# One table for states and sums: a four-layer graph network whose last layer gathers from the sums and scatters into them

## The chip, the cores and the metric

The kernel runs on one core of a Trainium2 chip. TensorE (PE in the profile) multiplies matrices, VectorE (DVE) and ScalarE (ACT) work element by element, GpSimd (POOL) issues here the indirect DMAs, which gather rows from a table in DRAM or scatter rows into it by a list of row numbers, and SyncE (SP) issues the plain DMAs. The engines run side by side and wait for each other through semaphores. The metric is the device time of one execution, in microseconds (us).

## The reference

100,000 nodes with 16 features each, and 50,000 edges from `src` to `dst`, sorted by `dst`. Four layers follow each other. Each normalises the state, cuts it at zero, computes something over the edges and adds it to the state:

```python
for layer in (L0, L1, L2, L3):
    h = jnp.maximum(_layernorm(x, axis=-1), 0.0)
    x = x + layer(h)

# L0: two attention layers over the edges and a projection
# L1: two relational layers; in each
out = x @ root + bias
for r in range(8):                      # edges of relation r, mean over each node
    out = out + (segment_sum(x[src] * mask_r, dst) / clip(cnt_r, 1)) @ W[r]

# L2
f = B + x * (1.0 - x / K) * (x / C - 1.0)                     # the node's own part
msg = edge_vals[:, None] * xi * xj / (D + E_ * xi + H * xj)   # xi = x[src], xj = x[dst]
f = f + segment_sum(msg, src)                                 # added up at the SOURCE

# L3
e = concatenate([h[src] @ Ws.T, he @ Ws.T, h[dst] @ Ws.T], axis=1) @ Wa.T
h_out = segment_sum(einsum('ei,eio->eo', h[src], W_rel[rel_type]) * e, dst)
```

## The kernel before

Everything is fp32. Edges lie in 128 partitions of T = 392 columns; one edge column is 128 edges, and one indirect DMA moves one column (128 rows of 16 numbers). Nodes are kept twice. The dense form has 100,000 nodes as 125 partitions of C = 800 columns (`XD`). The slot form has for each partition SLOTS = 400 columns (`X`), which belong to the destinations of the edges of that partition. A node with edges lives in its slot, the others in the dense part. A table in DRAM has ROWS = 1200 rows for each of 128 partitions: 400 slots and then 800 dense ones. `idx2` holds the row of the source of each edge, and `home_i` the place of each slot in the final output.

The work is a sequence of stages (`nc.Block()`), with a barrier between any two. These matter here, with their times in the profiled execution:

- 3493 to 4520, first half of layer 1 (`relation_pass("r1", ...)`, L1726). POOL gathers 392 columns (L1781); DVE expands each sub-block of 8 columns by relation, PE lifts and multiplies. SP also stores zeros into both tables `acc[0]` and `acc[1]`: two stores of 320 KB in each of 30 node steps (L1805).
- 4520 to 5428, second half of layer 1 (names `r_`). POOL gathers 392 columns (L2092) into a ring of 6 pieces of QN = 40 columns. PE lifts sub-blocks of 4 columns (L2124), waiting before a piece for its 40 columns. Around that run 30 node steps of 40 columns, in the order two dense ones and one of slots (`order`, `columns(n)`, `state(n)`). In a step DVE adds PE's products to the state (L2232 to L2238), normalises it (`ln_front`, `ln_back`, L414 to L425), and SP stores the rows to the table `t_mix` (L2110).
- 5428 to 6735, layer 2 (names `l_`, L2270 on). POOL gathers AHEAD = 80 columns from `t_mix` (L2302), and then loops over 392 columns: a scatter-add of column s (L2316) and the gather of column s + 80. Scatters alternate between two tables, so that column s waits for the landing of column s-2. Sums are made at the source, and sources may repeat in a column: for each sub-block of ES = 8 columns, DVE compares the sources within a column (`l_alike`), makes the messages (L2417 to L2422) and a list `l_uniq` of rows in which a repeated source stands once; PE adds up equal sources (L2357) and ACT copies the result (L2369). Between the sub-blocks DVE adds the node's own part to the state, `own(n)`, for which SP loads `t_mix` back, 30 times 320 KB. DVE waits for the gathers of 40 columns at once, ten times.
- 6735 to 6933, a stage between (names `d_`, L2433 on). For 15 windows of 80 columns SP loads both tables (L2456), DVE adds them to the state (L2482, L2483), normalises it, SP stores it to `t_last` (L2464), and for slots DVE makes `v_dst`, the destination's part of the last layer's score.
- 6933 to 8093, last layer. SP stores the dense state to `fin` (L2556). POOL gathers 392 columns from `t_last` (L2539). DVE makes a one-hot of the edge types (L2609); PE multiplies it with the relations' weights, 16 products and 16 weight loads for each sub-block of 8 columns (L2580); DVE multiplies with the gathered rows (L2626), adds up over a piece with scans (L2635) and adds the sums to the slots' state (L2638). POOL then scatters that piece's 40 columns into `fin` (L2549). A copy from `fin` to the output ends the program.

POOL's two helpers keep its queue of DMAs short: `paced` lets column s go when the batch of 8 columns two batches earlier has landed; `all_landed` waits for all batches of a range of columns.

The loop of layer 2 on POOL:

```python
for s in range(T):
    r = s % 2
    if s % ES == 0:
        hold(pool, uniq_ok, s // ES + 1)
        hold(pool, rows_ok, s // ES + 1)
    if s >= 2:
        pool.wait_ge(scat[r], 16 * (s // 2))
    pool.indirect_dma_start(acc[r], ..., rows[:, (s // ES) % RR, s % ES, :], None, compute_op=ALU.add
                            ).then_inc(scat[r], 16)
    if s + AHEAD < T:
        gather(s + AHEAD)
```

## Time and profile before

| | us |
|---|---|
| median of 3 runs | 8152.44 (8133.22 to 8157.42) |
| profiled execution | 8120.19 |
| its span in the trace | 8118.4 |
| mean granted clock of TensorE | 0.609 |
| POOL busy | 4266.3 (53%) |
| DVE busy | 3659.3 (45%) |
| PE busy | 3171.1 (39%) |
| ACT busy | 1170.9 (14%) |

Times of rows count from the start of the span. A row of a timeline gives the start, the duration, the engine, the line of the kernel, the operation with out<-in, and in brackets the engine's idle time before it with what ended it. The DMA engines together are lightly loaded (43 GB/s over the span); what counts is which engine waits in which stage, so rows are read by stage.

### The profile page before, as it was taken

What the parts mean: (1) busy time and instruction counts of PE and PEld (TensorE: products, weight loads), DVE (VectorE), ACT (ScalarE), POOL (GpSimd) and SP (SyncE); (2) the same over time, 40 slices, a digit from 0 to 9 for tenths busy, and PEclk for the clock granted to TensorE, in tenths of its full rate; (3) what the DMA queues carried; (4) which work ended last, traced back from release to release, by engine and by line L of the source; (5) the groups of instructions that cost most, each with busy time, mean ns of one, the idle gap of its engine ahead of it and who ended that gap; (6) DMA issues with size and microseconds to landing.
All of it is one profiled execution on the core that took longest, in us unless ns stands there. A gap on an engine that the chain in (4) does not pass through costs nothing. (4 is left out here: it accounts for less than half of the span.)

```text
span 8118.4 us, 44641 instructions
## 1 busy us (share of the span) xinstructions
PE 3171.1 (39%) x13056; PEld 2436.8 (30%) x13056; DVE 3659.3 (45%) x8866; ACT 1170.9 (14%) x1912; POOL 4266.3 (53%) x3949
## 2 busy tenths in 40 slices
PE   5799999721245114510177213531111110111331
PEld 3587655420134113410166202431101110110221
DVE  8533699730266226740044204783424217312464
ACT  0344555410022013300011000100000000000000
POOL 5544455557500755057600574127888881677555
PEclk9765899855566555555566556665555555555666
DMA  1111222201000212110122101122222223210111
GB/s 35 32 46 46 62 67 67 69 8 9 9 14 28 51 25 59 60 20 14 21 89 97 43 17 40 58 72 34 47 26 49 23 15 127 75 19 18 34 44 52
DMA packets 283353, 350.10 MB, mean 43 GB/s; under 512 B 133518, under 2 KB 204432, under 8 KB 281970
## 3 DMA queue, kind: packets, MB, share of 16 engines
q1 hardware_dynamic: 112158, 295.24, 10.9%
q0 software_dynamic: 169376, 41.40, 6.3%
q10 hardware_dynamic: 1576, 10.60, 0.5%
q8 instruction: 105, 1.72, 0.1%
q14 instruction: 138, 1.13, 0.0%
HBM read 231.06 MB, written 122.29 MB: 44 GB/s over the span
## 5 line engine op out<-in xcount | busy, mean ns | idle before, releaser
L2092 POOL DMA_INDIRECT r_ring<-t_rel,idx x392 | 386.4, 986 | 728.9 <-POOLq L118 504.6
L1451 POOL DMA_INDIRECT g_ring<-t_gat,idx x392 | 400.1, 1021 | 648.5 <-POOLq L118 459.4
L2316 POOL DMA_INDIRECT acc<-l_rows,l_uniq x392 | 630.3, 1608 | 125.3 <-issue 114.4
L2302 POOL DMA_INDIRECT l_ring<-t_mix,idx x392 | 423.4, 1080 | 412.5 <-POOLq L118 293.4
L502 POOL DMA_INDIRECT pay<-in_x,gidx x392 | 440.5, 1124 | 375.4 <-DVE a_act_t L587 276.5
L1781 POOL DMA_INDIRECT r_ring<-t_rel,idx x392 | 398.9, 1018 | 403.2 <-POOLq L118 278.8
L2580 PE MATMUL ps_l<-w_rel,l_pick 128*128 128x256 f32 x784 | 260.3, 504 | 828.6 <-DVE l_pick L2609 765.5
L2539 POOL DMA_INDIRECT l_ring<-t_last,idx x392 | 397.8, 1015 | 330.0 <-ACTq L2534 207.0
L2357 PE MATMUL ps_l<-l_msg,l_alike 128*128 128x16 f32 x784 | 176.2, 375 | 988.3 <-DVE l_msg L2422 910.6
L774 POOL DMA_INDIRECT t_sort<-pay,c_pos x392 | 386.5, 986 | 312.8 <-DVE c_pos L840 211.6
L866 PE MATMUL ps_c<-plane,c_hit 128*128 128x400 f32 x1568 | 544.2, 500 | 2.3 <-ACT c_hit L792 2.3
L2549 POOL DMA_INDIRECT fin<-X,home_i x393 | 396.9, 1010 | 241.4 <-DVE X L2638 122.0
L2357 PEld LDWEIGHTS ps_l<-l_msg,l_alike 128*128 128x128 f32 x784 | 171.0, 330 | 993.5 <-DVE l_msg L2422 915.6
L2580 PEld LDWEIGHTS ps_l<-w_rel,l_pick 128*128 128x128 f32 x784 | 200.6, 263 | 888.0 <-DVE l_pick L2609 780.5
L1112 POOL DMA_INDIRECT ring<-t_gat,src_i x336 | 342.5, 1019 | 152.7 <-issue 104.3
L2626 DVE TENSOR_TENSOR l_wide<-ps_l,l_ring 128x2048 f32<-128x2048 f32 x49 | 112.3, 2291 | 601.6 <-DMA acc<-l_rows,l_uniq 478.0
L866 PEld LDWEIGHTS ps_c<-plane,c_hit 128*128 128x128 f32 x1568 | 296.6, 190 | 210.8 <-ACT c_hit L792 2.7
L2012 DVE TENSOR_TENSOR r_row<-rb_row,r_ps 128x1280 f32<-128x1280 f32 x30 | 44.6, 1487 | 694.6 <-DMA pay<-in_x,gidx 371.8
L653 PEld LDWEIGHTS ps_a<-w_ext,a_act_t 96*128 96x128 f32 x1600 | 308.2, 274 | 64.5 <-DVE a_row L578 33.6
L635 PE MATMUL ps_a<-a_norm_t,w_dense 128*96 128x256 f32 x800 | 322.3, 545 | 3.9 <-issue 3.9
L653 PE MATMUL ps_a<-w_ext,a_act_t 96*128 96x34 f32 x1600 | 287.4, 338 | 35.7 <-DVE a_row L578 30.9
L1840 PE MATMUL r_ps<-rel_w,r_msg_t 128*128 128x32 f32 x784 | 178.6, 402 | 237.4 <-issue 236.4
(528 smaller groups left out, 8209.7 us busy)
## 6 DMA issues: line engine op xcount, KB each, us to landing
c_rows_d<-row_dst SPq DMA_DIRECT2D x98, 256.0 KB
l_keys<-row_at SPq DMA_DIRECT2D x49, 512.0 KB
l_typs<-row_typ SPq DMA_DIRECT2D x49, 512.0 KB
g_hs<-t_gat SPq DMA_DIRECT2D x30, 660.0 KB
acc<-r_zero SPq DMA_DIRECT2D x60, 320.0 KB
t_rel<-r_row SPq DMA_DIRECT2D x30, 640.0 KB
r_hs<-t_rel SPq DMA_DIRECT2D x30, 640.0 KB
d_gain<-acc SPq DMA_DIRECT2D x30, 640.0 KB
```

The lines of the kernel that those rows point to most:

```text
L502: pool.indirect_dma_start(pay[:, s, 8:PAY], None, x, bass.IndirectOffsetOnAxis(gidx[:, s:s + 1], 0)).then_inc(gat_in[s // BATCH], 16)
L653: last = mm(ps_o[:, node // 8, node % 8], act_t[:, u, P * m:P * (m + 1)], w2_ext[:], start=True, stop=True)
L774: pool.indirect_dma_start(t_sort, bass.IndirectOffsetOnAxis(pos[:, e:e + 1], 0), pay[:, e, :], None).then_inc(sent, 16)
L866: last = mm(ps[:, bank:bank + LO], hit[:, b, j, P * s:P * (s + 1)], plane[:, b, LO * j:LO * (j + 1)], start=(j == 0), stop=(j == 1))
L1451: pool.indirect_dma_start(ring[:, s % (NR * QN), :], None, t_gat2, bass.IndirectOffsetOnAxis(idx2[:, s:s + 1], 0)).then_inc(gat_in[s // BA ...
L1781: pool.indirect_dma_start(ring[:, s % (NR * QN), :], None, table, bass.IndirectOffsetOnAxis(idx2[:, s:s + 1], 0)).then_inc(gat_in[s // BAT ...
L2092: pool.indirect_dma_start(ring[:, s % (NR * QN), :], None, t_rel2, bass.IndirectOffsetOnAxis(idx2[:, s:s + 1], 0)).then_inc(gat_in[s // BA ...
L2302: pool.indirect_dma_start(ring[:, s, :], None, t_mix, bass.IndirectOffsetOnAxis(idx2[:, s:s + 1], 0)).then_inc(gat_in[s // BATCH], 16)
L2316: pool.indirect_dma_start(acc[r], bass.IndirectOffsetOnAxis(uniq[:, s:s + 1], 0), rows[:, (s // ES) % RR, s % ES, :], None, compute_op=ALU.add
L2539: pool.indirect_dma_start(ring[:, s, :], None, t_last, bass.IndirectOffsetOnAxis(idx2[:, s:s + 1], 0)).then_inc(gat_in[s // BATCH], 16)
L2549: pool.indirect_dma_start(fin, bass.IndirectOffsetOnAxis(home_i[:, s:s + 1], 0), X[:, s, :], None).then_inc(sent[s // BATCH], 16)
L2580: last = mm(ps[:, at:at + 256], pick[:, e % 2, s], w_rel[:].rearrange("p i o -> p (i o)"), start=True, stop=True)
```

## The change

There is one table, `acc`, in place of `acc[0]`, `acc[1]`, `t_last` and `fin`. All slots stand first in it (DENSE = 128 * 400 rows), then all dense nodes in the output's order, and row numbers follow that. In every stage `columns_of` splits its ranges accordingly.

- First half of layer 1: the stores of zeros go (one for the spare rows stays); DVE waits for its own 8 columns before it expands them, not for the piece's 40.
- Second half of layer 1: PE waits for 8 columns before each second sub-block. The node's own part of layer 2 is now done here, at the end of each node step, and SP stores the state with it to `acc`.
- Layer 2: the scatter-adds go into the states in `acc`; each waits for the landing of the one before it. AHEAD is 16. DVE waits for 8 columns at a time. `own(n)` and its loads are gone.
- The stage between is removed.
- Last layer: POOL gathers states, not normalised rows, from `acc`. SP loads the slots' states from `acc` into `X` in 5 parts; DVE normalises these and makes `v_dst` at the start of the stage, and normalises each piece of gathered rows, in two parts around the scans of the piece before (`edge_front`, `edge_back`), with the root on ACT. POOL scatters the slots into `acc` when all gathers and the 5 loads have landed. The output is copied from `acc`.

```diff
     def columns_of(table, lo, n):
-        return table[0:P * ROWS].rearrange("(p r) f -> p r f", r=ROWS)[:, lo:lo + n, :]
+        if lo < SLOTS:
+            return table[0:DENSE].rearrange("(p r) f -> p r f", r=SLOTS)[:, lo:lo + n, :]
+        return table[DENSE:P * ROWS].rearrange("(p c) f -> p c f", c=C)[:, lo - SLOTS:lo - SLOTS + n, :]
...
-                                for a in acc:
-                                    sp.dma_start(columns_of(a, QN * n, QN), zero[:].rearrange("p (q f) -> p q f", f=FEAT)
-                                                 ).then_inc(zeroed, 16)
...
-                                all_landed(dve, gat_in, QN * i, QN * i + w)
+                            all_landed(dve, gat_in, c0, c0 + ES)
...
                         sp.dma_start(columns_of(t_mix, columns(n), QN), row[:, n % 2]).then_inc(out_s[n % 2], 16)
+                        hold(sp, own_ok, n + 1)
+                        sp.dma_start(columns_of(acc, columns(n), QN), state(n)).then_inc(own_out, 16)
...
-                        if s == 0:
-                            all_landed(pe, gat_in, QN * i, QN * i + widths[i])
+                        if s % 2 == 0:
+                            all_landed(pe, gat_in, QN * i + ES * s, QN * i + ES * (s + 2))
...
-                        ln_back(step, row[:, n % 2], t).then_inc(row_ok, 1)
+                        h, xc = row[:, n % 2], state(n)
+                        ln_back(step, h, t).then_inc(row_ok, 1)
                         dve.wait_ge(row_ok, n + 1)
+                        step.link(v.tensor_scalar(grow[:], h, -1.0 / 5.0, 1.0, ALU.mult, ALU.add))
+                        step.link(v.tensor_tensor(grow[:], grow[:], h, ALU.mult))
+                        step.link(v.scalar_tensor_tensor(grow[:], h, -1.0, grow[:], ALU.add, ALU.mult))
+                        v.scalar_tensor_tensor(xc, grow[:], 0.1, xc, ALU.add, ALU.add).then_inc(own_ok, 1)
...
-            AHEAD = 2 * QN
+            AHEAD = 2 * ES
...
-                        if s >= 2:
-                            pool.wait_ge(scat[r], 16 * (s // 2))
-                        pool.indirect_dma_start(acc[r], bass.IndirectOffsetOnAxis(uniq[:, s:s + 1], 0),
+                        if s:
+                            pool.wait_ge(scat, 16 * s)
+                        pool.indirect_dma_start(acc, bass.IndirectOffsetOnAxis(uniq[:, s:s + 1], 0),
...
-                        if e % (QN // ES) == 0:
-                            i = e // (QN // ES)
-                            all_landed(dve, gat_in, QN * i, QN * i + widths[i])
+                        all_landed(dve, gat_in, ES * e, ES * (e + 1))
...
-                        for n in own_at.get(e, []):
-                            own(n)
...
-                        pool.indirect_dma_start(ring[:, s, :], None, t_last,
+                        pool.indirect_dma_start(ring[:, s, :], None, acc,
...
-                    pool.wait_ge(dense_out, 16)
+                    all_landed(pool, gat_in, 0, T)
+                    for k in range(NW):
+                        pool.wait_ge(x_in[k], 16)
...
-                        pool.indirect_dma_start(fin, bass.IndirectOffsetOnAxis(home_i[:, s:s + 1], 0),
+                        pool.indirect_dma_start(acc, bass.IndirectOffsetOnAxis(home_i[:, s:s + 1], 0),
...
-                    sp.dma_start(fin[0:NP].rearrange("(p c) f -> p c f", c=C), XD[:]).then_inc(dense_out, 16)
+                    for k in range(NW):
+                        sp.dma_start(X[:, WQ * k:WQ * (k + 1)], columns_of(acc, WQ * k, WQ)).then_inc(x_in[k], 16)
...
+                    hold(pe, vdst_ok, 1)
...
+                    front(0)
+                    for k in range(NW):
+                        if k + 1 < NW:
+                            front(k + 1)
+                        part = t[k % 2]
+                        step.link(v.scalar_tensor_tensor(dot[:], part["cent"], 0.0, bcast(c_row[:, 2:3, :], [P, WQ, FEAT]),
+                                                         ALU.max, ALU.mult))
+                        to = v_dst[:, WQ * k:WQ * (k + 1)]
+                        step.link(v.tensor_reduce(to, dot[:], AX_X, ALU.add))
+                        hold(dve, root_ok, k + 1)
+                        step.link(v.reciprocal(part["root"], part["root"]))
+                        step.link(v.tensor_tensor(to, to, part["root"], ALU.mult))
+                    dve.sem_inc(vdst_ok, 1)
...
+                    def edge_front(i):
+                        w = widths[i]
+                        all_landed(dve, gat_in, QN * i, QN * i + w)
+                        part = {"sum": te["sum"][:, 0:w], "var": te["var"][:, 0:w], "cent": te["cent"][:, 0:w],
+                                "sq": te["sq"][:, 0:w]}
+                        ln_front(step, ring[:, QN * i:QN * i + w], part).then_inc(var_ok, 1)
+
+                    def edge_back(i):
+                        w = widths[i]
+                        hold(dve, root_ok, NW + i + 1)
+                        part = {"root": te["root"][:, 0:w], "cent": te["cent"][:, 0:w]}
+                        step.link(ln_back(step, h_edge[:, 0:w], part))
...
                     for i in range(NE):
                         b, w = i % 2, widths[i]
-                        all_landed(dve, gat_in, QN * i, QN * i + w)
+                        edge_back(i)
...
+                        if i + 1 < NE:
+                            edge_front(i + 1)
```

On POOL, at the start of layer 2's loop, a row is one indirect DMA; names in brackets are semaphores by their first owner (`a_gat_in34` and `a_gat_in31` here stand for the rows and the list). Before:

```order
L2302 DMA l_ring<-t_mix,idx 128x16 [waits s_wts] x8
L2316 DMA acc<-l_rows,l_uniq 153728x16 [waits a_gat_in34,a_gat_in31]
L2302 DMA l_ring<-t_mix,idx 128x16
L2316 DMA acc<-l_rows,l_uniq 153728x16
L2302 DMA l_ring<-t_mix,idx 128x16
L2316 DMA acc<-l_rows,l_uniq 153728x16 [waits a_gat_in27]
```

The same place after, where `a_gat_in31` is the scatters' own semaphore:

```order
L2307 DMA l_ring<-t_mix,idx 128x16 x16
L2320 DMA acc<-l_rows,l_uniq 153728x16 [waits a_gat_in30,a_gat_in27]
L2307 DMA l_ring<-t_mix,idx 128x16
L2320 DMA acc<-l_rows,l_uniq 153728x16 [waits a_gat_in31]
L2307 DMA l_ring<-t_mix,idx 128x16
```

The first wait for a scatter stood at the third one, and stands now at the second.

On DVE, at the end of a node step in the second half of layer 1 (`ln_back` is L424, L425 before and L426, L427 after). Before:

```order
L2207 TENSOR_REDUCE r_Y<-r_chosen 128x64
L424 RECIPROCAL r_ln_small<-r_ln_small 128x40
L425 SCALAR_TENSOR_TENSOR r_row<-r_ln_cent,r_ln_small 128x640
L2232 TENSOR_TENSOR XD<-XD,rb_row 128x640
L2235 TENSOR_TENSOR XD<-XD,r_ps 128x640
```

After:

```order
L2211 TENSOR_REDUCE r_Y<-r_chosen 128x64
L426 RECIPROCAL r_ln_small<-r_ln_small 128x40
L427 SCALAR_TENSOR_TENSOR r_row<-r_ln_cent,r_ln_small 128x640
L2252 TENSOR_SCALAR r_grow<-r_row 128x640
L2253 TENSOR_TENSOR r_grow<-r_grow,r_row 128x640
L2254 SCALAR_TENSOR_TENSOR r_grow<-r_row,r_grow 128x640
L2255 SCALAR_TENSOR_TENSOR XD<-r_grow,XD 128x640
L2236 TENSOR_TENSOR XD<-XD,rb_row 128x640
L2239 TENSOR_TENSOR XD<-XD,r_ps 128x640
```

Four operations of 640 elements in a partition stand between the normalised rows and the next step's sum.

On DVE, at the end of a piece in the last layer. Before:

```order
L2631 TENSOR_TENSOR l_Y<-l_mrow,l_u 128x128
L2635 SCALAR_TENSOR_TENSOR l_Y<-same,l_Y 128x40 x16
L2638 TENSOR_TENSOR X<-X,l_Y 128x640
L2639 COPY_PREDICATED l_kept<-head_mask,l_Y 128x640
L2643 COPY l_Y<-l_Y 128x16
L2609 TENSOR_SCALAR l_pick<-l_typs,lane 128x1024
```

After (`l3e_` are the buffers of the edge normalisation):

```order
L2582 TENSOR_TENSOR l_Y<-l_mrow,l_u 128x128
L416 TENSOR_REDUCE l3e_ln_small<-l_ring 128x40
L417 SCALAR_TENSOR_TENSOR l3e_ln_cent<-l3e_ln_small,l_ring 128x640
L419 TENSOR_TENSOR l3e_ln_sq<-l3e_ln_cent 128x640
L420 TENSOR_REDUCE l3e_ln_small<-l3e_ln_sq 128x40
L421 TENSOR_SCALAR l3e_ln_small<-l3e_ln_small 128x40
L2588 SCALAR_TENSOR_TENSOR l_Y<-same,l_Y 128x40 x16
L2591 TENSOR_TENSOR X<-X,l_Y 128x640
L2592 COPY_PREDICATED l_kept<-head_mask,l_Y 128x640
L2596 COPY l_Y<-l_Y 128x16
L426 RECIPROCAL l3e_ln_small<-l3e_ln_small 128x40
L427 SCALAR_TENSOR_TENSOR l_h_edge<-l3e_ln_cent,l3e_ln_small 128x640
```

Five operations stand ahead of the sixteen scans and the sum that POOL's scatters wait for, and two behind it.

## Rows read from the trace of the kernel before

**Rows 1.** Windows of core 0: us, then busy us and instructions by engine, clock, DMA.

```profile
4520.00:5134.00 614.00, 145.66 (x565) 113.79 (x566) 157.46 (x246) 27.25 (x65) 385.12 (x391) 0.55 0.13 31
5134.00:5428.00 294.00, 170.78 (x829) 142.32 (x828) 260.04 (x433) 39.44 (x93) 1.25 (x2) 0.70 0.19 61
5428.00:6735.00 1307.00, 176.83 (x786) 171.45 (x786) 423.67 (x1414) 12.89 (x49) 1053.78 (x784) 0.50 0.24 35
6933.00:7455.00 522.00, 75.11 (x210) 57.79 (x210) 99.76 (x129) 0.00 (x0) 397.81 (x392) 0.56 0.15 34
7455.00:8093.00 638.00, 186.41 (x578) 143.84 (x578) 327.76 (x415) 0.00 (x0) 396.58 (x394) 0.65 0.11 33
```

The engines stand in the order PE, PE's weight loads, DVE, ACT, POOL.

**Rows 2.** Timeline of POOL in layer 2's loop and at its end.

```profile
5546.72 1.64 POOL L2316 DMA_INDIRECT acc<-l_rows,l_uniq  x1 [0.30 <-issue]
...
6573.88 1.58 POOL L2316 DMA_INDIRECT acc<-l_rows,l_uniq  x1 [0.31 <-DMA acc<-l_rows,l_uniq]
...
6577.05 1.58 POOL L2316 DMA_INDIRECT acc<-l_rows,l_uniq  x1 [0.30 <-issue]
...
6584.59 1.54 POOL L2316 DMA_INDIRECT acc<-l_rows,l_uniq  x1 [0.31 <-issue]
6586.44 1.54 POOL L2316 DMA_INDIRECT acc<-l_rows,l_uniq  x1 [0.30 <-issue]
6589.17 1.59 POOL L2316 DMA_INDIRECT acc<-l_rows,l_uniq  x1 [1.19 <-DMA acc<-l_rows,l_uniq]
```

**Rows 3.** What POOL waited for before L2316: us in total, times.

```profile
  DMA acc<-l_rows,l_uniq: 10.9, 30
```

**Rows 4.** Timeline, layer 1's second half: a gather, and PE's first lift.

```profile
4573.56 0.94 POOL L2092 DMA_INDIRECT r_ring<-t_rel,idx  x1 [0.30 <-issue]
...
4576.10 0.45 PE L2124 MATMUL r_ps<-ident,r_ring 128*128 128x128 f32 x1 [45.50 <-DMA r_ring<-t_rel,idx]
```

**Rows 5.** Timeline, start of layer 2: the sixteenth gather and the first rows.

```profile
5462.53 1.54 POOL L2302 DMA_INDIRECT l_ring<-t_mix,idx  x1 [0.30 <-issue]
...
5472.74 0.17 DVE L2412 TENSOR_TENSOR l_uniq<-l_away,idx_f 128x8 int32<-128x8 f32 x1
...
5497.61 0.23 DVE L2417 TENSOR_SCALAR l_den<-l_ring 128x128 f32<-128x128 f32 x1 [24.70 <-DMA l_ring<-t_mix,idx]
...
5500.18 3.60 PE L2357 MATMUL ps_l<-l_msg,l_alike 128*128 128x16 f32 x16 [60.80 <-issue]
```

**Rows 6.** Groups of DVE from 5134 to 5428: busy us, mean ns, idle before.

```profile
L2235 DVE TENSOR_TENSOR XD<-XD,r_ps 128x640 f32<-128x640 f32 x12 | 9.8, 821 | 0.9 <-PE r_ps L2158 0.6
...
L2235 DVE TENSOR_TENSOR X<-X,r_ps 128x640 f32<-128x640 f32 x7 | 5.7, 821 | 0.2
```

L2235 runs once in each node step.

**Rows 7.** Timeline of DVE in a node step of that stretch.

```profile
5223.34 0.82 DVE L425 SCALAR_TENSOR_TENSOR r_row<-r_ln_cent,r_ln_small 128x640 f32<-128x640 f32 x1
```

**Rows 8.** Waits of DVE from 5134 to 5428: us in total, times, longest.

```profile
DVE r_chosen L2204 <- PE r_ps L2134: 6.1, 13, 1.1
```

**Rows 9.** Waits of POOL from 4515 to 5140, in the same columns.

```profile
POOL r_ring L2092 <- PE r_ps L2124: 104.0, 3, 44.4
```

**Rows 10.** Timeline of SP's queue: the stage between begins, the last layer begins.

```profile
6735.46 1.90 SPq L2456 DMA_DIRECT2D d_gain<-acc  x4
...
6933.49 0.32 SPq L2556 DMA_DIRECT2D fin<-XD  x1
```

**Rows 11.** Timeline of DVE: a normalising pass; two sub-blocks of the last layer.

```profile
6922.16 1.49 DVE L417 TENSOR_TENSOR d_ln_sq<-d_ln_cent 128x1280 f32<-128x1280 f32 x1
...
7096.64 2.29 DVE L2626 TENSOR_TENSOR l_wide<-ps_l,l_ring 128x2048 f32<-128x2048 f32 x1 [36.92 <-issue]
...
7141.44 2.29 DVE L2626 TENSOR_TENSOR l_wide<-ps_l,l_ring 128x2048 f32<-128x2048 f32 x1 [36.95 <-DMA acc<-l_rows,l_uniq]
```

**Rows 12.** Groups of DVE from 7455 to 8093, while the last layer scatters.

```profile
L2626 DVE TENSOR_TENSOR l_wide<-ps_l,l_ring 128x2048 f32<-128x2048 f32 x38 | 87.1, 2291 | 280.4 <-DMA acc<-l_rows,l_uniq 278.6 <-issue 1.0
```

L2626 runs once in each of the 49 sub-blocks.

**Rows 13.** Waits of POOL from 7455 to 8095: us in total, times, longest.

```profile
POOL fin L2549 <- DVE X L2638: 122.0, 7, 31.8
```

155 lines of the change are left out of this document (43 added, 112 removed).

## The prediction, made before the changed kernel ran

> **What bounds the kernel now.** I read the engines' busy time in windows first, one for each stage that the change touches, because a share of the whole span mixes stages with different limits [rows 1]. In layer 2 (5428 to 6735) POOL is busy 1054 of 1307 us and no other engine is near that: the stage lasts as long as POOL takes to issue 392 gathers and 392 scatter-adds. In the last layer POOL is busy 398 of 522 us while it gathers and 397 of 638 us while it scatters; there it waits. In the second half of layer 1, from POOL's last gather on (5134 to 5428), DVE is busy 260 of 294 us. So a microsecond of POOL counts in layer 2, a microsecond of DVE counts in the tail of layer 1's second half, and DVE's work in the last layer counts in part.
>
> Next I read POOL's timeline in layer 2 [rows 2]. Pairs of a scatter and a gather follow each other 3.17 us apart where nothing disturbs them (6573.88 to 6577.05): the scatter takes 1.58, and the gather with the gaps around it leaves 1.59 us between the end of one scatter and the start of the next. At the loop's end, with no gather left, scatters start 1.85 us apart (6584.59 to 6586.44). Over the loop with gathers the mean pair is (6577.05 - 5546.72) / 312 = 3.30 us, the landings of gathers and other disturbances in it.
>
> **The change, part by part.**
>
> *Layer 2, lead-in.* POOL runs 16 gathers ahead and not 80. The 16th starts at 5462.53 [rows 5] and its slot ends at 5464.4. The first scatter must then wait for the first rows: the list of targets is ready at 5472.9, DVE's six small operations take 2.6 us (5497.61 to 5500.18), PE 3.6, and ACT's copy a little [rows 5]. That gives about 5480, so POOL idles 15.5 us. The 64 gathers that move into the loop cost 3.30 - 1.85 = 1.45 us each there and 1.25 in the lead-in (4573.56 to the next slot: 0.94 and a gap of 0.30 [rows 4]): 64 x 0.20 = 13. Together +28.
>
> *Layer 2, one accumulator.* Before, scatter s waits for scatter s-2, which has a whole scatter more to land; all such waits cost POOL 10.9 us, in 30 of them [rows 3]. Now s waits for s-1, and its only cover is the 1.59 us of the gather between them; behind the wait on POOL's queue stand the next gather and every later scatter. What one scatter-add needs to land does not stand alone in the trace. From below: a gather that ends at 4574.50 lets PE start at 4576.10, 1.60 later [rows 4], which the cover hides: nothing. From above: at the loop's end a scatter that isn't held starts 0.30 + 1.54 + 0.30 = 2.15 us (rounded up) after the end of the one that it waits for, and few were held, so most land within 2.15, which is 0.56 more than the cover. A late one stands among them: 6589.17 starts 3.04 us after the end of the scatter of 6584.59 [rows 2]. So the 376 pairs cost 0 to 210 us. Reading, adding and writing should take longer than the gather's 1.60, and some are late; I take 0.3 us a pair, nearer to the middle than to either end: **+113**. The last 16 scatters have no gather between them and go from 1.85 apart to 1.54 + 1.59 + 0.3, some 3.4: 16 x 1.5, about +22 (19 to 28). DVE loses the own-state steps here and SP their loads; DVE is busy 424 of 1307 us, so this is worth little, -10 for gathers less disturbed (0 to -49, the part of the mean pair above 3.17 over the loop). Layer 2 in sum: 28 + 113 + 22 - 10 = **+153** (0 to 265).
>
> The Trainium skill has a rule on this wait: "DMA: Bandwidth & Descriptors", section "Anatomy of one DMA — SWDGE (gpsimd) path", gives each DMA issued from GpSimd some 2.0 us of fixed time, most of it the write's receipt from the target memory, heaviest for HBM. Counted from the issue's end, that exceeds the cover by 0.41 us a pair; an estimate by that page is 154 in place of 113, and a total near 8255. The gather's 1.60 lies below the page's figure, but its target is on chip; no row shows a lone write to HBM.
>
> *Layer 1, second half.* DVE gets four operations more in each of 30 node steps, 128x640 each, 0.82 us as its neighbours take [rows 7]: 3.28 us a step. 12 + 7 = 19 steps stand after POOL's last gather [rows 6], where DVE is the bound: 62 us, less the 6.1 that DVE waits there for PE's product [rows 8], +56. The 11 steps before it (36 us) stand beside POOL, with DVE busy 157 of 614 us [rows 1]; mostly hidden, +10. SP's new wait and store stand between a step's store and a later load; loads run two steps ahead, so nothing. Lifts that wait for 8 columns and not for 40 can start 32 gathers of 1.25, or 40 us, earlier: PE's first stands at 4576.10 after 45.5 us of idle time [rows 4]. POOL stood 104.0 us for lifts in three waits [rows 9], so this gains 0 to 40, and I take -10, since the room is used up again by the third wait. In sum **+56** (15 to 92).
>
> *Layer 1, first half.* 60 stores of zeros leave SP's queue and DVE's products wait for their own 8 columns. Nothing is seen to wait for those stores, and the stage's end is POOL's issue and the work behind it as before: 0, with -10 as a bound.
>
> *The stage between.* It begins with SP's loads at 6735.46, and SP's first instruction of the last layer stands at 6933.49 [rows 10]. All of it goes: **-198**. Its sums are done by the scatter-adds into the table, its normalisation by DVE in the last layer.
>
> *The last layer.* Five normalisations of 80 columns, about six passes of 1.49 us [rows 11] and small ones, 10 us each, stand ahead of the destinations' scores, and PE's first product waits for these. DVE has room (100 of 522 us busy [rows 1]), so the 50 us are covered by the gathers, but three things leak. First, gathers beside DVE's passes: one took 1.54 [rows 5] and one 0.94 [rows 4]; 0.6 more for some 13 gathers is +8 (0 to 22). Second, the first product moves from some 5 to some 60 us after the stage's start. Sub-blocks come 44.8 us apart there (7096.64 to 7141.44 [rows 11]: while POOL issues without a pause, the 32 matrix instructions of one take about 1.4 us each), so one or two fewer of the 49 are done in the gather phase, and each then costs DVE 327.76 / 38 = 8.6 us in the scatter phase [rows 1, 12]: +12 (0 to 40). Third, each piece has its edge normalisation: four passes of 0.82 ahead of the states that POOL waits for and two operations behind them, 3.7 to 5.0 us; POOL waits for a piece's states seven times, 122.0 us in all [rows 13], so it is paid seven times: 7 x 4.4 = +31. In sum **+51** (26 to 97). Behind DVE's wait for ACT's root stand the piece's own products; ACT has nothing else to do.
>
> **Sum.** 153 + 56 + 0 - 198 + 51 = +62. The profiled execution took 8120.19, so its changed form would take 8182. The median of the runs is 8152.44, 32 above it; the same sum gives 8152 + 62 = **8214**.
>
> **The rivals.** *A, the landing is always covered* (faster). If a scatter-add counts as landed within the 1.59 us, as the gather nearly did, the 113 are nothing and the sum is -51: 8101. For it speaks the gather's 1.60, against it late ones such as 6589.17 [rows 2]. The sum is nought at a mean excess of 0.14 us a pair; below that the change gains.
>
> *B, too little lead* (much slower). With 16 ahead, the last gather of a sub-block stands some eight pairs before the scatter that needs its rows. If the chain from it to the rows (landing 1.60, DVE 2.6, PE 3.6, ACT, and what stands ahead on DVE's queue, perhaps 11 us in all) takes over 8 x 3.17 = 25.4 us, POOL waits in each of 49 sub-blocks; at 5 us each that is 245 more: 8459. DVE's order speaks for it, since each sub-block's comparisons stand ahead of its products; the sum of 11 against 25.4 speaks against it.
>
> *C, layer 1 hides its part* (the same). If the earlier lifts shorten POOL's 104 us and the tail begins with fewer steps left, the 56 become -10 and the sum -4: 8148. Against it speak DVE's 260 of 294 us [rows 1].
>
> That the change doesn't do what it says has no weight: the stage between is gone as a whole.
>
> **How the numbers follow.** Forecast 0.55, A 0.18, C 0.20, B 0.07. The likeliest gives 8214. A measurement of this kernel can tell some 0.3%, 24 us, from no change. The forecast's own range, its bounds combined, is 8140 to 8300, nearly all above 8177; A is faster by more than 24 and C within it. So faster 0.18, same 0.20, slower 0.62. The range leaves out B, a part of A and a little of the forecast: 8090 to 8310.
>
> **What would show it.** Layer 2: scatters some 3.6 us apart on average, and POOL's waits for the accumulator near 113 us, show the landing term; 3.2 to 3.3 and few such waits show A; long waits for ACT's rows show B. Layer 1: the tail after POOL's last gather should be some 350 us and not 294; 285 shows C. Last layer: POOL should wait some 30 to 45 us more for states while it scatters. If a stage of some 200 us still stood ahead of the last layer's first gather, the reasoning would be void. The prediction goes wrong most easily in the landing time, which no row shows alone.

## The result and the profile after

The changed kernel is slower: the ratio of its time to that of the kernel before is 1.0045 (95% interval 1.0031 to 1.0060), with medians of 8171.4 and 8137.94 us over 20 runs each. The forecast was slower too, but by 1.0076 against the median then known, and 1.0093 against that of the 20 runs. It named 8214 us, and the time lies inside its range of 8090 to 8310. By the ratio 37 us were lost, by the medians 33, where 62 had been summed up, so the direction stands and the size does not.

The profiled execution took 8146.0 us with a span of 8144.3. These are its windows for the stages of [rows 1], in the same columns; the stage between is gone.

```profile
4546.00:5142.00 596.00, 139.32 (x581) 110.76 (x581) 191.41 (x292) 26.86 (x65) 391.71 (x391) 0.56 0.15 36
5142.00:5488.00 346.00, 177.84 (x811) 148.44 (x811) 314.94 (x508) 39.65 (x93) 1.33 (x2) 0.66 0.21 71
5488.00:6932.00 1444.00, 176.87 (x786) 171.49 (x786) 336.64 (x1295) 12.98 (x49) 1052.93 (x784) 0.50 0.20 25
6932.00:7456.00 524.00, 78.33 (x226) 59.99 (x226) 172.41 (x203) 2.06 (x8) 401.55 (x392) 0.57 0.14 29
7466.00:8119.00 653.00, 177.78 (x556) 136.73 (x555) 343.06 (x450) 1.65 (x7) 392.57 (x393) 0.64 0.10 31
```

POOL's busy time in layer 2 is what it was (1053 us against 1054), but the stage takes 1444 us and not 1307: what was added there is waiting. In layer 1's tail DVE is busy 315 of 346 us, still the bound. In the last layer's scatter phase POOL's busy time is nearly unchanged (393 us against 397) and the phase is longer.

A stage is best measured from its first instruction to the first of the next one. The forecast stands beside it:

| stage | before | after | change | forecast |
|---|---|---|---|---|
| all ahead of layer 1 | 3497.0 | 3517.8 | +20.8 | 0 |
| layer 1, first half | 1027.9 | 1028.3 | +0.4 | 0 |
| layer 1, second half | 904.1 | 941.8 | +37.7 | +56 |
| layer 2 | 1306.5 | 1443.9 | +137.4 | +153 |
| the stage between | 198.0 | none | -198.0 | -198 |
| last layer | 1184.9 | 1212.5 | +27.6 | +51 |

The first row can't be put down to the change. The very first stage alone, up to the first scatter of the sort, took 924, 960 and 947 us in the three profiles made of the kernel before and of experiments built on it, and between 893 and 982 in eleven of the changed kernel and its variants: one execution differs from another by tens of us there, more than the two groups differ. The last row is at the low end of what the changed kernel's last layer takes: it was 1211 to 1232 us in the eight other profiles that hold it uncut, 1226 in the middle of all nine. With that value the five rows sum up to about +20, below the timed 25 to 49 but not far from it; what makes up the rest, some 15 us, no run shows.

POOL's timeline in layer 2 shows where its waiting lies; these rows answer to [rows 2], and the last one, what POOL waited for ahead of L2320, to [rows 3].

```profile
6831.82 1.58 POOL L2320 DMA_INDIRECT acc<-l_rows,l_uniq  x1 [0.50 <-DMA acc<-l_rows,l_uniq]
6833.70 0.99 POOL L2307 DMA_INDIRECT l_ring<-t_mix,idx  x1 [0.30 <-issue]
6835.15 1.58 POOL L2320 DMA_INDIRECT acc<-l_rows,l_uniq  x1 [0.47 <-DMA acc<-l_rows,l_uniq]
6837.04 0.98 POOL L2307 DMA_INDIRECT l_ring<-t_mix,idx  x1 [0.30 <-issue]
6838.57 1.57 POOL L2320 DMA_INDIRECT acc<-l_rows,l_uniq  x1 [0.55 <-DMA acc<-l_rows,l_uniq]
...
  DMA acc<-l_rows,l_uniq: 230.2, 357
```

Nearly every scatter now waits for the one ahead of it: 357 of 392 waits are ended by the landing, where 30 were. The mean wait is 0.64 us where the ordinary gap is 0.30, so the landings cost 230.2 - 357 x 0.30 = 123 us in these waits.

### The profile page after: what moved, and what is told of

The parts are those of the page before. It is cut to its first block and busy times, and to the rows that moved or that the text cites. A ratio compares the mean times of both kernels' runs of the same rounds, so it can differ in the third digit from the quotient of the medians.

```text
span 8144.3 us, 44429 instructions
## 1 busy us (share of the span) xinstructions
PE 3159.2 (39%) x13056; PEld 2429.9 (30%) x13056; DVE 3573.4 (44%) x8836; ACT 1170.4 (14%) x1912; POOL 4277.0 (53%) x3949
## 5 line engine op out<-in xcount | busy, mean ns | idle before, releaser
L2320 POOL DMA_INDIRECT acc<-l_rows,l_uniq x392 | 651.3, 1662 | 261.7 <-DMA acc<-l_rows,l_uniq 230.2
L2307 POOL DMA_INDIRECT l_ring<-t_mix,idx x392 | 401.7, 1025 | 463.8 <-POOLq L120 344.6
L2460 POOL DMA_INDIRECT acc<-X,home_i x393 | 393.2, 1001 | 269.9 <-DVE X L2591 141.8
L2448 POOL DMA_INDIRECT l_ring<-acc,idx x392 | 402.0, 1026 | 132.6 <-issue 122.0
L2577 DVE TENSOR_TENSOR l_wide<-ps_l,l_h_edge 128x2048 f32<-128x2048 f32 x49 | 112.3, 2291 | 556.7 <-DMA pay<-in_x,gidx 519.4
```

The lines of the kernel that those rows point to most:

```text
L2307: pool.indirect_dma_start(ring[:, s, :], None, t_mix, bass.IndirectOffsetOnAxis(idx2[:, s:s + 1], 0)).then_inc(gat_in[s // BATCH], 16)
L2320: pool.indirect_dma_start(acc, bass.IndirectOffsetOnAxis(uniq[:, s:s + 1], 0), rows[:, (s // ES) % RR, s % ES, :], None, compute_op=ALU.ad ...
L2448: pool.indirect_dma_start(ring[:, s, :], None, acc, bass.IndirectOffsetOnAxis(idx2[:, s:s + 1], 0)).then_inc(gat_in[s // BATCH], 16)
L2460: pool.indirect_dma_start(acc, bass.IndirectOffsetOnAxis(home_i[:, s:s + 1], 0), X[:, s, :], None).then_inc(sent[s // BATCH], 16)
```

## Experiments: what layer 2 pays for

Each ratio below is to the kernel before as it was timed beside that experiment. Its median was 8114 to 8160 us from one occasion to the next, so ratios are compared, and stages by their profiles; each run has one profile.

**A second accumulator again.** Everything else of the change stays. The second table is not added to the states, so half of layer 2's sums are missing.

```diff
-                        if s:
-                            pool.wait_ge(scat, 16 * s)
-                        pool.indirect_dma_start(acc, ...
+                        r = s % 2
+                        if s >= 2:
+                            pool.wait_ge(scat[r], 16 * (s // 2))
+                        pool.indirect_dma_start((acc, acc_b)[r], ...
...
```

> The changed kernel with two accumulators in layer 2 again: odd columns are added into a second, zeroed table, and a scatter-add waits for the last but one. Left out: nothing adds the second table to the states, so half of layer 2's sums are missing. The 16 gathers ahead stay. If the wait for the landing of the scatter just before is what layer 2 pays for, its pairs go from 3.53 us back to 3.30 (376 x 0.23 = 87) and the 16 last scatters from 3.25 to 1.85 (22): some 105 us less than the changed kernel, ratio to the kernel before 0.991 to 0.993. If the short lead of 16 gathers is what costs, or landings are covered, layer 2 stays at 1444 us and the ratio at 1.0045.

Measured: 0.9845 (0.9829 to 0.9862). From the first gather to the last scatter layer 2 takes 1281.3 us, where the changed kernel takes 1432.4: 151 less, not 105. In its timeline the scatters stand 3.17 us apart, and the last row shows that the waits for a landing (44 of them) are no more than the ordinary gap.

```profile
6109.78 1.58 POOL L2327 DMA_INDIRECT acc_b<-l_rows,l_uniq  x1 [0.30 <-issue]
6111.66 0.99 POOL L2313 DMA_INDIRECT l_ring<-t_mix,idx  x1 [0.31 <-issue]
6112.95 1.58 POOL L2327 DMA_INDIRECT acc<-l_rows,l_uniq  x1 [0.30 <-issue]
...
  DMA acc<-l_rows,l_uniq: 13.4, 44
```

The wait for the scatter just before is the whole loss of layer 2 and a little more. Its loop ran at (6790.2 - 5588.1) / 376 = 3.20 us a pair, below the 3.30 of the kernel before, from which I had reckoned; that is some 39 of the 46 us by which the gain is larger than expected.

**The same wait put into the kernel before.** Here nothing is missing and no state has moved.

```diff
-                        if s >= 2:
-                            pool.wait_ge(scat[r], 16 * (s // 2))
+                        if s:
+                            pool.wait_ge(scat[1 - r], 16 * ((s + 1) // 2))
```

> The kernel before with one edit: in layer 2 every scatter-add waits for the landing of the one just before it (in the other table). All results stay the same. Landing theory: 312 pairs at 0.23 us more (72) and 80 scatters at the loop's end without a gather between them, 3.25 apart and not 1.85 (112): +184 us, ratio 1.021 to 1.024. If landings are covered by the gather: only the 80 last ones may pay, ratio at most 1.014; if the landing costs nothing: 1.000.

Measured: 1.0221 (1.0169 to 1.0273), with POOL's waits for a landing at 340.0 us in 367 of them; layer 2 goes from 1296.6 to 1512.4 us (first gather to last scatter). This one edit costs 216 us in the old kernel's profile, and 193 between the medians. It costs more there than in the new one because the 80 scatters at the end of the old loop have no gather between them: they stand 3.31 us apart and not 1.85, 80 x 1.46 = 117 us.

**More gathers ahead.**

```diff
-            AHEAD = 2 * ES
+            AHEAD = 2 * QN
```

> The changed kernel with 80 gathers ahead in layer 2 and not 16. Landing theory: a gather between two scatters is nearly free, since the scatter behind it would have waited; ahead of the loop it costs its 1.25 us. 64 x (1.25 - 0.28) = 62, less POOL's idle 17.8 us ahead of the first scatter: 44 us more than the changed kernel, ratio to the kernel before 1.010. Rival (the short lead is what makes layer 2 longer): faster than the changed kernel, ratio below 1.002.

Measured: 1.0112 (1.0063 to 1.0161); layer 2 takes 1489.0 us to its last scatter, 57 more than in the changed kernel. The short lead is no loss but a gain: a gather between two scatters hides in a wait that is there anyway. The rival of too little lead (B) falls with it: in the profile POOL's idle time is ended by rows or their list before the first scatter only, and that one starts 52.3 us after the first gather, close to what the prediction worked out (5480 less 5429):

```profile
5487.91 0.94 POOL L2307 DMA_INDIRECT l_ring<-t_mix,idx  x1 [344.65 <-POOLq L120]
...
5540.21 1.63 POOL L2320 DMA_INDIRECT acc<-l_rows,l_uniq  x1 [17.80 <-DVE l_uniq L2395]
```

**What the own part had cost in layer 2.** In the kernel before, DVE's four operations of `own(n)` are left out, so that this part of the states is missing; SP's loads stay.

```diff
-                        h, u, xc = hs[:, b], grow[:, b], state(n)
-                        step.link(v.tensor_scalar(u, h, -1.0 / 5.0, 1.0, ALU.mult, ALU.add))
-                        step.link(v.tensor_tensor(u, u, h, ALU.mult))
-                        step.link(v.scalar_tensor_tensor(u, h, -1.0, u, ALU.add, ALU.mult))
-                        v.scalar_tensor_tensor(xc, u, 0.1, xc, ALU.add, ALU.add).then_inc(own_ok, 1)
+                        dve.sem_inc(own_ok, 1)
```

> The kernel before without the four DVE operations of own(n) in layer 2 (left out, so that the node's own part is missing from the states; SP's 30 loads stay). If these operations slow POOL's issue in layer 2, the mean pair goes from 3.30 to 3.19 us as in the run with two tables: 312 x 0.11 = 34 less, ratio 0.995 to 0.996. If it is SP's loads of 320 KB that disturb the scatters, or nothing of it: ratio 1.000.

Measured: 0.9981 (0.9954 to 1.0007), which alone is not clear of nothing. In the trace layer 2 takes 1271.0 us from the first gather to the last scatter and not 1296.6: 26 less. DVE's work had room there, but POOL's DMA instructions beside it took longer: in the loop of the kernel before a gather took 1.06 us on the mean and a scatter 1.62, here 1.00 and 1.60, while undisturbed ones take 0.99 and 1.58.

**A comparison in smaller pieces.** In the changed kernel, 44 of the scatters take over 2.1 us, one in most sub-blocks, and stand beside DVE's comparison (the first row is a scatter of the usual length, and the first of its sub-block):

```profile
6135.03 1.58 POOL L2320 DMA_INDIRECT acc<-l_rows,l_uniq  x1 [1.04 <-DMA acc<-l_rows,l_uniq]
...
6223.94 1.23 DVE L2387 TENSOR_TENSOR l_alike<-l_keys,idx_f 128x1024 f32<-128x1024 f32 x1
...
6224.29 2.33 POOL L2320 DMA_INDIRECT acc<-l_rows,l_uniq  x1 [0.37 <-DMA acc<-l_rows,l_uniq]
```

All 44 began within 0.6 us after the comparison had begun. The order matters: in the run with two accumulators a scatter was under way when the comparison began in 46 of 49 sub-blocks, and none of these took over 1.69 us. Two rows of that run:

```profile
6103.22 1.62 POOL L2327 DMA_INDIRECT acc_b<-l_rows,l_uniq  x1 [0.30 <-issue]
6103.74 1.22 DVE L2396 TENSOR_TENSOR l_alike<-l_keys,idx_f 128x1024 f32<-128x1024 f32 x1
```

The edit in the changed kernel:

```diff
-                        v.tensor_tensor(alike[:, b], keys[:, b], bcast(idx2_f[:, cols]...
+                        for s in range(0, ES, 2):
+                            two = slice(ES * e + s, ES * e + s + 2)
+                            v.tensor_tensor(alike[:, b, s:s + 2], keys[:, b, s:s + 2], bcast(idx2_f[:, two]...
```

> The changed kernel with DVE's comparison of sources in layer 2 (one operation of 128x1024, 1.23 us, in each sub-block) split in four of 128x256. In the changed kernel 44 of the 392 scatter-adds take 2.2 to 2.5 us and not 1.58, one in most sub-blocks. If these are the ones that begin together with that operation, the four short ones hold POOL for less: some 44 x 0.6 = 25 us less, ratio to the kernel before 1.001 to 1.002. If the long scatters have to do with the landing before them, nothing changes: 1.0045.

Measured: 1.0059 (1.0031 to 1.0087), no gain. The long scatters are gone (none over 2.0 us), but the time came back as waits: 41 scatters now start 2.7 to 3.6 us after the end of the one before, all at the same place in their sub-block, which the changed kernel had twice. One of them:

```profile
6117.89 1.58 POOL L2320 DMA_INDIRECT acc<-l_rows,l_uniq  x1 [0.39 <-DMA acc<-l_rows,l_uniq]
6119.77 0.99 POOL L2307 DMA_INDIRECT l_ring<-t_mix,idx  x1 [0.30 <-issue]
6122.95 1.58 POOL L2320 DMA_INDIRECT acc<-l_rows,l_uniq  x1 [2.19 <-DMA acc<-l_rows,l_uniq]
```

Layer 2 is 9 us shorter to its last scatter, 1423.7. My reading, that only the length of the comparison mattered, fell: whether the scatter is long in its issue or late in its landing, the sub-block loses about the same.

**SP's load doubled.** The late landings that are left had another suspect.

```diff
+                        if e >= 2:
+                            hold(sp, msg_ok, e - 1)
+                        if e:
+                            sp.wait_ge(twice_in, 16 * e)
+                        sp.dma_start(twice[:]..., row_at[ES * e:ES * (e + 1)]... .partition_broadcast(P)
+                                     ).then_inc(twice_in, 16)
...
```

> The changed kernel with SP's load of 512 KB of sources for each sub-block of layer 2 issued a second time, into a buffer that nothing reads, some 20 us after the first. In the changed kernel 72 of the 376 waits between the end of a scatter-add and the start of the next are over 2.1 us, where the median is 1.78; in the rows that I looked at one of them stands behind that load in each sub-block. If the loads are what makes a landing late, the late ones double to some 140 and layer 2 takes 25 to 40 us more than the 1444 of the changed kernel, ratio to the kernel before 1.008. If late landings have another cause (DVE's operations at the same place): 1444 again, ratio 1.0045.

Measured: 1.0033 (1.0012 to 1.0054), and layer 2 at 1426.1 us to its last scatter, no longer than the changed kernel's 1432.4. Twice the bytes of this load cost nothing, and 77 gaps were over 2.1 us where 72 had been, so this suspicion fell. The trace of the changed kernel says what most of these long gaps are. 46 of the 72 stand before the first scatter of a sub-block, as at 6135.03 above, where POOL also goes through its waits for the list and the rows (`hold(pool, ...)`). By the trace's semaphore records the last part of the scatter before has landed there 1.48 us after that scatter's end, no later than elsewhere (1.47 in the middle), but the next one starts 0.79 us after the landing and not 0.27, although rows and list had been ready for 20 us and more. So what is longer there is POOL's way through its waits, and no landing is late. Of the other 26, 22 stand before the fourth scatter of a sub-block, and there the landing itself is late, some 1.9 us; why, stays open.

## Experiments: what the moved work costs

**No own part in layer 1.** Left out of the changed kernel are the four DVE operations; the states lack that part.

```diff
-                        step.link(v.tensor_scalar(grow[:], h, -1.0 / 5.0, 1.0, ALU.mult, ALU.add))
-                        step.link(v.tensor_tensor(grow[:], grow[:], h, ALU.mult))
-                        step.link(v.scalar_tensor_tensor(grow[:], h, -1.0, grow[:], ALU.add, ALU.mult))
-                        v.scalar_tensor_tensor(xc, grow[:], 0.1, xc, ALU.add, ALU.add).then_inc(own_ok, 1)
-                        dve.wait_ge(own_ok, n + 1)
+                        dve.sem_inc(own_ok, 1)
```

> The changed kernel without the four DVE operations of the node's own part of layer 2 in the second half of layer 1 (left out, so that this part is missing from the states; SP's stores of the states stay). Theory: DVE bounds the tail behind POOL's last gather, so the tail goes from 346 us back to 290 to 300, some 50 us less than the changed kernel, ratio to the kernel before 0.998. Rival: the operations are hidden and the stage is longer through SP's stores or the lifts: within 10 us of the changed kernel, ratio 1.003 to 1.005.

Measured: 0.9982 (0.9962 to 1.0001), as expected. Two rows give the stage, here of this kernel: POOL's last gather of layer 1 and its first of layer 2.

```profile
L2093 POOL DMA_INDIRECT r_ring<-t_rel,idx x392: 940/944/1801, 4489.9 to 5102.4; - x196
...
L2303 POOL DMA_INDIRECT l_ring<-t_mix,idx x392: 938/987/7768, 5397.1 to 6781.4; - x196
```

The same rows of the changed kernel:

```profile
L2093 POOL DMA_INDIRECT r_ring<-t_rel,idx x392: 940/944/1935, 4546.1 to 5142.0; - x196
...
L2307 POOL DMA_INDIRECT l_ring<-t_mix,idx x392: 940/987/7772, 5487.9 to 6868.3; - x196
```

The tail is 5397.1 - 5102.4 = 295 us without the operations and 5487.9 - 5142.0 = 346 with them; before it was 294. So the stores to `acc`, which stay here, cost nothing in the tail, and rival C falls: layer 1 does not hide the operations. The gathers took 612 us here and 596 with the operations (586 to 607 in the profiles that have the operations): the part of the stage ahead of the tail gets shorter where DVE has more to do. The waits for lifts fell from [rows 9] to 84.2 us in the changed kernel and are 107.5 here, which is enough for the 16 us; why the lifts come sooner, no run shows.

**Lifts that wait for 40 columns again.**

```diff
-                        if s % 2 == 0:
-                            all_landed(pe, gat_in, QN * i + ES * s, QN * i + ES * (s + 2))
+                        if s == 0:
+                            all_landed(pe, gat_in, QN * i, QN * i + widths[i])
```

> The changed kernel with one edit: in the second half of layer 1, PE waits before a piece for all of its 40 columns again, and not for 8. If the earlier lifts shorten POOL's waits, its gathers there take some 610 us again and not 596: 10 to 14 us more than the changed kernel, ratio to the kernel before 1.006. If they are worth nothing: as the changed kernel, 1.0045.

Measured: 1.0040 (1.0013 to 1.0068), and 944.2 us for the stage where the changed kernel takes 941.8 (its gathers took 603 us, inside the range just named). Waiting for 8 columns is worth nothing that can be seen.

**No normalisation of the gathered rows** in the last layer; raw rows are used.

```diff
-                        ln_front(step, ring[:, QN * i:QN * i + w], part).then_inc(var_ok, 1)
...
-                        step.link(ln_back(step, h_edge[:, 0:w], part))
+                        pass
...
-                            h = h_edge[:, ES * s:ES * (s + 1)]
+                            h = ring[:, cols]
```

> The changed kernel with the normalisation of the gathered rows in the last layer left out (the raw rows are used; the slots' states are still normalised for the destinations' scores). Theory of the prediction: a piece's four passes ahead of the states that POOL waits for cost 20 to 31 us in the scatter phase: ratio to the kernel before 1.001 to 1.002, and POOL's waits for states go from 142 us back to some 120. Rival: the later start of the products (behind the slots' normalisation) costs, and the edge passes are covered: within 8 us of the changed kernel.

Measured: 1.0010 (0.9995 to 1.0025). The last layer takes 1202.6 us, 24 less than the 1226 in the middle of the uncut ones, and its scatter phase 643 where those have 652 to 672. POOL's waits for states sum to 131 us and not the expected 120; in the uncut ones they are 140 to 166. The third leak of the prediction (+31) is there, at about 25.

**No normalisation of the slots' states**; the scores are made from raw states.

```diff
-                        ln_front(step, X[:, WQ * k:WQ * (k + 1)], t[k % 2]).then_inc(var_ok, 1)
...
-                        step.link(v.scalar_tensor_tensor(dot[:], part["cent"], 0.0, ...
+                        step.link(v.scalar_tensor_tensor(dot[:], X[:, WQ * k:WQ * (k + 1)], 0.0, ...
```

> The changed kernel with the five normalisations of the slots' states at the start of the last layer left out (the destinations' scores are made from the raw states; SP's loads and the edge normalisation stay). If the late first product costs sub-blocks in the gather phase, as the prediction says (+12, and gathers slowed by +8), the last layer gets 10 to 25 us shorter, ratio to the kernel before 1.002 to 1.003. If DVE's room while POOL gathers covers all of it: 1.0045.

Measured: 1.0037 (1.0015 to 1.0059), within the interval of the changed kernel. In its one profile the last layer takes 1192.7 us, some 30 less than the middle of the uncut ones, but the ratio lies only 0.0008, some 7 us, below that of the changed kernel. Inconclusive. The trace of the changed kernel itself says more on the late first product:

```profile
6987.36 0.58 PE L2483 MATMUL ps_l<-l_v_dst,back 128*128 128x1 f32 x2 [110.49 <-DVEq L2531]
...
6998.42 2.29 DVE L2577 TENSOR_TENSOR l_wide<-ps_l,l_h_edge 128x2048 f32<-128x2048 f32 x1
7006.31 2.29 DVE L2577 TENSOR_TENSOR l_wide<-ps_l,l_h_edge 128x2048 f32<-128x2048 f32 x1
7014.42 2.29 DVE L2577 TENSOR_TENSOR l_wide<-ps_l,l_h_edge 128x2048 f32<-128x2048 f32 x1
7051.98 2.29 DVE L2577 TENSOR_TENSOR l_wide<-ps_l,l_h_edge 128x2048 f32<-128x2048 f32 x1 [29.72 <-DMA pay<-in_x,gidx]
7096.78 2.29 DVE L2577 TENSOR_TENSOR l_wide<-ps_l,l_h_edge 128x2048 f32<-128x2048 f32 x1 [36.96 <-DMA pay<-in_x,gidx]
```

The matrix product that waits for the scores stands 55 us after the stage's start, as forecast, and the first of the sub-blocks' products behind it at 60. But in the kernel before the work did not start with the stage either:

```profile
6955.74 6.06 PE L2580 MATMUL ps_l<-w_rel,l_pick 128*128 128x256 f32 x16 [21.64 <-DVE l_pick L2609]
6986.77 0.75 DVE L2609 TENSOR_SCALAR l_pick<-l_typs,lane 128x1024 f32<-128x1024 f32 x1 [31.09 <-DMA l_ring<-t_last,idx]
...
6988.28 2.29 DVE L2626 TENSOR_TENSOR l_wide<-ps_l,l_ring 128x2048 f32<-128x2048 f32 x1
```

Its first product stood 22 us into its stage, behind the load of the edge types, and then DVE waited 31 us for the gathers of the first piece; so its first multiplication (L2626) came 55 us into the stage. In the changed kernel that multiplication (6998.42) comes 67 us into the stage, 12 later; without the slots' normalisation it was 63. The second and third follow at a fast pitch of 8 us, until the pitch of 44.8 sets in as in the kernel before, and 12 sub-blocks are done when the gathers end, one more than before. So no sub-block was lost.

## Experiments: a version that beats both

**Scatters in pairs.** DVE compares an odd column with the even one before it too, PE adds equal sources of both columns into the even one, and so the two columns of a pair share no row. Both scatters are issued without a wait between them, then both gathers; one landing in two is waited for, behind 2.9 us of gathers. Everything is computed.

```diff
-                        if s:
+                        if s and s % 2 == 0:
                             pool.wait_ge(scat, 16 * s)
...
-                        if s + AHEAD < T:
+                        if s % 2 and s + AHEAD < T:
+                            gather(s - 1 + AHEAD)
                             gather(s + AHEAD)
...
+                            if s % 2 == 0:
+                                last = nc.tensor.matmul(to, cross[:, b, s // 2], msg[:, b, s + 1], start=False, stop=True)
...
+                        step.link(v.tensor_tensor(cross[:, b], keys[:, b, 0:ES:2], bcast(idx2_f[:, odd]...
+                        v.tensor_reduce(met[:, b], cross[:, b], AX_X, ALU.add)
```

> The changed kernel with layer 2's scatter-adds taken in pairs: DVE also compares the sources of an odd column with those of the even one before it, and PE adds equal sources of both columns into the even one (four more products in a sub-block), so that the two columns of a pair share no row. POOL issues both scatters of a pair without a wait between them, then the two gathers, and waits for landings once in a pair, behind both gathers. All of the sums are made. Landing theory: the cover is 2.9 us and not 1.59, more than the 1.8 to 2.4 us that the changed kernel's scatters wait, so the pitch of a column falls from 3.53 to some 3.2 us: 376 x 0.33 = 125 less, ratio to the kernel before 0.989. If something else than the landing holds the loop (rows from DVE, PE and ACT, whose work grows here): no gain, ratio 1.004 or more.

Measured: 0.9940 (0.9919 to 0.9960), 8109.7 us. Layer 2 takes 1345.8 us to its last scatter, 87 less than the changed kernel; waits for a landing are 12.6 us in seven of them. The pitch of a column is (6829.4 - 5577.2) / 376 = 3.33 and not 3.2; most of the difference is one gather in most sub-blocks that began beside the comparison and took some 1.0 us longer:

```profile
6113.75 1.22 DVE L2395 TENSOR_TENSOR l_alike<-l_keys,idx_f 128x1024 f32<-128x1024 f32 x1
6113.83 2.04 POOL L2311 DMA_INDIRECT l_ring<-t_mix,idx  x1 [0.30 <-issue]
```

**Pairs, with the comparisons split and a shorter own part.**

The split is that of the run above; the own part's constant goes into the bias:

```diff
+                    step.link(v.tensor_scalar(rb2_row[:], rb2_row[:], 1.0, 0.1, ALU.mult, ALU.add))
...
+                        step.link(v.scalar_tensor_tensor(grow[:], h, -6.0, h, ALU.add, ALU.mult))
+                        step.link(v.scalar_tensor_tensor(grow[:], grow[:], 5.0, h, ALU.add, ALU.mult))
+                        v.scalar_tensor_tensor(xc, grow[:], -1.0 / 5.0, xc, ALU.mult, ALU.add).then_inc(own_ok, 1)
```

> The kernel with scatters in pairs, and two more edits. DVE's comparisons in layer 2 are split in operations of 128x256 (in the run with pairs, 44 gathers took 1.9 to 2.1 us and not 0.98 to 1.02, those that began with the 1.22 us comparison): 44 x 0.7 = 31 us less, if the length of that operation is what holds POOL. The node's own part takes three DVE operations in a node step and not four (the constant 0.1 goes into the bias ahead, which the normalisation takes out again): 19 x 0.6 = 11 us less in the tail of layer 1. Together some 40 us below the run with pairs: ratio to the kernel before 0.989. If neither matters: 0.994.

Measured: 0.9873 (0.9829 to 0.9917), 8030.2 us in four runs, faster than both kernels. In the profile layer 2 is 15 us shorter than with pairs alone (1330.8), half of what I expected of the split: no gather is long any more, but waits for a landing went from 12.6 us in seven to 51.1 in 51. The second half of layer 1 takes 923.4 and not 941.8 us, but not for the reason expected: its tail is 338.4 us and was 340.5, not 11 less. The rest came ahead of the tail, in POOL's gathers (585 us and not 601), where the profiles differ by as much without this edit.

## Why the prediction was right in sign and too large

- **Layer 2, the own part that left (-10, measured -36): the step that failed most clearly.** The prediction said that DVE was no bound there and priced its departure at little. From the first gather to the last scatter layer 2 grew by 136 us. The lead-in is worth +21 (forecast +28): the first scatter comes 65 us sooner, and 64 more pairs cost 3.20 - 1.85 us each. One accumulator for two costs 151. So 136 - 21 - 151 = -36 is left for the departure, of which the run without these operations shows 26 directly; what the other 10 are (SP's loads that went too, DVE's shorter waits) no run separates. The bound of -49 held it. An engine that is not the bound slowed the one that was.
- **Layer 2, the landing (+113 and +22): mechanism right, size a little small.** It measured 151. Between the end of a scatter and the start of the next stand 1.87 us on the mean (1.78 in the middle), and 1.61 in the run with two tables: 0.26 a pair, 98 in all, where the prediction took 0.3. The last 16 cost 24, as forecast. The rest, 29, is scatters that took longer, the 44 beside DVE's comparison above all, which the prediction did not have. Rival A falls: the landing is not covered. That 0.3 came so near is in part luck: the prediction picked it between 0 and 0.56, and no row then showed it.
- **The page on that wait.** The Trainium skill ("DMA: Bandwidth & Descriptors", "Anatomy of one DMA — SWDGE (gpsimd) path") puts some 2.0 us of fixed time on each DMA issued from GpSimd. The trace agrees in kind; the middle here, 1.78 with the start of the next scatter in it, lies below that figure, and no run shows how much of it is the write's receipt.
- **Layer 1, second half (+56): 38 in the profile, 34 to 51 in the nine that have the operations, 40 in the middle.** The tail grew by 52, near the forecast 56. The lifts' -10 is nothing by the run with 40 columns; what was forecast as a cost ahead of the tail (+10) came as a gain of 14 (POOL's gathers took 596 us and not 610), which no run explains.
- **The stage between (-198): as forecast.** There is no stage ahead of the last layer's first gather.
- **The last layer (+51): 28 in the profile, some 42 in the middle.** The edge normalisation is 25 of the forecast 31, and POOL's waits for states grew by 20 us in the profile and 37 in the middle of the uncut ones, near the forecast 30 to 45. The term for the late first product (+12) is not seen: no sub-block was lost. It took the first product to start some 5 us into the stage, where it stood at 22, and overlooked that DVE waits for the first piece's gathers anyway. Its reading of the pitch of 44.8 us, that the 32 matrix instructions take some 1.4 us each, is not what the rows show either: at that pitch the 16 products of a sub-block take 5 to 7 us, and DVE stands idle for 37 us ahead of L2626 [rows 11], where the program has it wait for them; what fills that time, no run shows. The slower gathers (+8) are 3: 523 us against 520. A cost of 10 us was overlooked, between POOL's last gather and its first scatter, where 1.4 us stood before:

```profile
7455.40 1.10 POOL L2448 DMA_INDIRECT l_ring<-acc,idx  x1 [0.30 <-issue]
7466.31 0.99 POOL L2460 DMA_INDIRECT acc<-X,home_i  x1 [9.82 <-issue]
...
L416 DVE TENSOR_REDUCE l_ln_small<-X x5: 1477/1486/1486, 6936.2 to 6973.1; 128x80 f32<-128x1280 f32 x5
...
L2453 POOLq EVENT_SEMAPHORE  x5: 690/699/708, 7460.7 to 7466.3; - x5
...
POOL acc L2460 <- DVE X L2591: 141.8, 6, 57.5
```

  POOL waits there for its gathers to land, since it then scatters into the table that they read, and for the five loads of `X` (L2453). DVE had read what was loaded from 6936 to 6973 (L416), so these five waits had nothing left to wait for; yet they stand 1.4 us apart on POOL's queue, and 5.6 of the 9.8 us go from the first of them to the first scatter. The last row is a wait of POOL in us, times and longest, which answers to [rows 13].
- **The sum and the base.** With the middle values, layer 2 came 16 lower than forecast, layer 1 16 and the last layer 9, which makes about +20 by stages; the medians have +33, and the forecast had +62. The median of three runs, 8152.44, stood 14.5 us above that of twenty; that, and the 28.5 us by which the sum lies above the 33, make the 43 us between 8214 and 8171. In layer 2 the misses partly cancel, and that is luck: the landing came 16 dearer, the own part and the lead-in 33 cheaper.

What stays open: why the landing before a sub-block's fourth scatter is late, what the pitch of 44.8 us in the last layer is made of, why the gathers of layer 1's second half end sooner with more work on DVE, and what the slots' normalisation costs in the last layer.

## What to carry to other kernels

Two accumulators that alternate are cover for a landing, not storage: before they are folded into one, look for the time between the end of a transfer and the start of the one that must wait for it, and for what can stand there. Where conflicting updates force the wait, make neighbours free of conflicts (here by adding up equal targets over two columns) and put two transfers before each wait and all other issues behind them. A pass moved off an engine with room can still be a gain where it was, and a loss where it goes, if that place is the one stretch in which its engine is the bound.

## What the runs showed of the hardware

- A scatter-add of 128 rows of 64 bytes to DRAM landed 1.47 us (middle) after the end of its instruction on POOL, and let the next one start 1.78 us after that end. Before the first scatter of a sub-block, where two more waits stand on POOL's queue, the start came 0.79 us after the landing and not 0.27.
- Five waits on POOL's queue for loads that DVE had already used stood 1.4 us apart (7460.7 to 7466.3).
- DVE's comparison of 128x1024 elements (1.22 us) lengthened a DMA instruction of POOL that began up to 0.6 us after it, from 1.58 to 2.2 to 2.5 us (scatter) or from 0.98 to 2.04 (gather). A scatter that had begun before the comparison was not lengthened (1.69 us at most in 46 of the run with two tables). Cut into four, the comparison left no scatter over 1.84 us, but in 41 sub-blocks one landing then came about as much later.
- 49 more loads of 512 KB on SP's queue changed neither POOL's waits (224 us against 230) nor the stage (1426 us against 1432).
